# C11's two products added in memory by an accumulating DMA, the LoRA indices spread by TensorE, and h summed in wider operations

**Trace summary.** The page is one execution under the profiler, slowest core; times in us unless marked ns, Lnnn a source line. Parts: engine busy times, 40 slices in busy tenths (PEclk is TensorE's granted clock), DMA queues, the critical chain, the costliest instruction groups (busy, mean ns, idle before and its releaser), DMA issues.

```text
span 179.6 us, 2290 instructions
## 1 busy us (share of the span) xinstructions
PE 174.7 (97%) x852; PEld 137.8 (77%) x852; DVE 117.4 (65%) x151; ACT 73.2 (41%) x99; POOL 24.8 (14%) x28
## 2 busy tenths in 40 slices
PE   7999999999999999999999999999999999999992
PEld 5786786667886887888888778768788888888881
DVE  4777999999999999922381257099990275620023
ACT  3318529406529499252422021750520735326000
POOL 1074348284020000000003200000000000000000
PEclk9999999999999999999999999999999999999999
DMA  6899992462003060998068200015000000604106
GB/s 173 292 395 386 390 387 87 172 209 91 0 0 117 0 231 8 277 331 317 9 232 248 108 0 0 4 47 187 2 0 0 4 0 0 235 0 175 62 0 234
DMA packets 12779, 24.28 MB, mean 135 GB/s; under 512 B 1760, under 2 KB 1760, under 8 KB 12768
## 3 DMA queue, kind: packets, MB, share of 16 engines
q1 hardware_dynamic: 11808, 20.98, 33.4%
q0 software_dynamic: 960, 3.15, 5.0%
HBM read 15.74 MB, written 8.39 MB: 134 GB/s over the span
## 4 chain that ended last, share of the span: by engine, by line
PE 66%; DVE 19%; issue 5%; DMA 3%; ACT 3%; POOL 2%; SPq 1%; DVEq 0%; ACTq 0%
PE g L723 12%; PE g L719 12%; PE g L727 12%; PE h L719 8%; PE h L727 8%; PE h L723 8%; DVE x_lo L506 4%; DVE hq L583 3%; DMA w_raw<-w 3%; DVE w_lo L495 2%; PE h L732 2%; DVE w_raw L513 1%; DVE x_sb L547 1%; DVE fa L598 1%; DVE w_raw L518 1%
## 5 line engine op out<-in xcount | busy, mean ns | idle before, releaser
L332 ACT ACTIVATE x_hi<-x_sb 128x1024 fp32r<-128x1024 f32 (+1 forms) x32 | 30.3, 950 | 49.1 <-PE h L719 12.1
L506 DVE TENSOR_TENSOR x_lo<-x_sb,x_hi 128x1024 fp32r<-128x1024 f32 (+1 forms) x20 | 20.8, 1044 | 17.6 <-ACT x_hi L332 17.3
L719 PE MATMUL g<-x_hi,w_hi 128*128 128x512 f32 x96 | 31.5, 396 | 0.1
L727 PE MATMUL g<-x_hi,w_lo 128*128 128x512 f32 x96 | 30.6, 390 | 0.0
L506 DVE TENSOR_TENSOR x_over<-x_sb,x_hi 128x1024 fp32r<-128x1024 f32 x12 | 14.7, 1223 | 12.9 <-ACT x_hi L332 12.9
L719 PEld LDWEIGHTS g<-x_hi,w_hi 128*128 128x128 f32 x96 | 17.8, 188 | 5.6 <-issue 1.0
L723 PE MATMUL h<-x_lo,w_hi 128*128 128x512 f32 x64 | 20.8, 391 | 0.3 <-DVE x_lo L506 0.3
L719 PE MATMUL h<-x_hi,w_hi 128*128 128x512 f32 x64 | 21.0, 394 | 0.0
L727 PEld LDWEIGHTS g<-x_hi,w_lo 128*128 128x128 f32 x96 | 18.0, 188 | 3.8
L723 PE MATMUL g<-x_lo,w_hi 128*128 128x512 f32 x64 | 20.9, 392 | 0.0
L727 PE MATMUL h<-x_hi,w_lo 128*128 128x512 f32 x64 | 20.7, 390 | 0.0
(11 more groups left out here) (67 smaller groups left out, 239.3 us busy)
## 6 DMA issues: line engine op xcount, KB each, us to landing
x_sb<-x SPq DMA_DIRECT2D x32, 256.0 KB, 5.2
out<-fa SPq DMA_DIRECT2D x24, 256.0 KB, 2.2
w_raw<-w SPq DMA_DIRECT2D x16, 256.0 KB, 6.9
out<-fb SPq DMA_DIRECT2D x8, 256.0 KB, 2.0
a_raw<-lora_a,a_at POOLq DMA_INDIRECT x8, 3.5
b_raw<-lora_b,b_at POOLq DMA_INDIRECT x4, 6.2
idx_sb<-idx SPq DMA_DIRECT2D x1, 4.0 KB, 4.8
bias_sb<-bias SPq DMA_DIRECT2D x1, 4.0 KB, 10.6
```

The lines of the kernel that those rows point to most:

```text
L332: nc.scalar.activation(x_high(s, p, k), x_source(p, k), ACT.Copy).then_inc(x_hi_done[p], 1)
L506: nc.vector.tensor_tensor(x_low(s, p, k), x_source(p, k), x_high(s, p, k).bitcast(F32), ALU.subtract).then_inc(x_lo_done[p], 1)
L719: return nc.tensor.matmul(bank[j][:], w_high(p, k)[:, j * P:(j + 1) * P], x_high(s, p, k), start=start, stop=False, skip_group_check=p in ...
L727: return nc.tensor.matmul(bank[j][:], w_low(p, k)[:, j * P:(j + 1) * P], x_high(s, p, k), start=False, stop=(k == HALF - 1), skip_group_ch ...
```

**Starting point.**

- median of 3 runs: 180.74 us (180.59 to 180.82)
- the profiled execution's own time: 181.42 us
- its span in the profile: 179.6 us
- TensorE busy (matmul): 174.7 us, 97%
- VectorE busy: 117.4 us, 65%
- ScalarE busy: 73.2 us, 41%
- GpSimd busy: 24.8 us, 14%
- chain that ended last: PE 66%, DVE 19%, issue 5%, DMA 3%, ACT 3%, POOL 2%

**Reference program.**

```python
base_out = jnp.einsum('bti,oi->bto', x, W) + b          # x (8, 256, 1024) float32
A = lora_As[adapter_mapping]                            # (8, 1024, 16)
Bm = lora_Bs[adapter_mapping]                           # (8, 16, 1024)
lora_h = jnp.einsum('bti,bir->btr', x, A)
lora_out = jnp.einsum('btr,bro->bto', lora_h, Bm)
return x + base_out + lora_out * SCALING                # SCALING = 32 / 16
```

**Modification.** C11's two parts no longer meet on VectorE. The part from h is copied to fa and stored; when that store has landed, ScalarE copies the part from g, with the bias, to the same fa buffer (`f1`), and GpSimd's queue sends it with an accumulating DMA that adds it to what lies in memory (`add_c11`). `c11` is gone.

The indices are loaded as one row of 8 numbers from ScalarE's queue, turned to float32 by GpSimd, and spread over 128 partitions by a matmul with ones that stands ahead of the first product; the addresses of the gathers are made from that PSUM bank. The warm-up matmuls read a constant instead of a tile that VectorE cleared.

h is summed in halves: ScalarE reads two of the four groups in one operation of 64 partitions, VectorE adds the two others in one, and then two narrow additions join the rest.

The first tile of W is loaded in two halves on two queues and its high parts are made by ScalarE and VectorE in halves; the last tile of the output is added and stored in two halves on two queues. The order on ScalarE and VectorE in the first superchunk is changed, and the second low-rank product into h stands behind S3T3 instead of ahead of it.

```diff
+                    sp.wait_ge(h_read, 12 * s + j + 1)
                     store(2 * s, j, fa[:, j, :], fa_stored[j])
                 if s + 1 < SUPERS:
                     for k in range(HALF):
...
@@ -266,23 +287,25 @@
 
                         sp.wait_ge(ring_read, x_tile(s, S4B22, k) + 1)
                         load_x(s + 1, B22, k)
+            sp.wait_ge(h_read, 12 * SUPERS)
+            sp.dma_start(out[CHUNKS - 1, :, LAST:LAST + N // 2], fb[:, HALF - 1, FIRST]).then_inc(fb_stored[HALF - 1], 16)
             for j in range(HALF):
                 sp.wait_ge(fa_stored[j], SUPERS * 3 * 16)
-                sp.wait_ge(fb_stored[j], SUPERS * 16)
+                sp.wait_ge(c11_added[j], SUPERS * 16)
+                sp.wait_ge(fb_stored[j], SUPERS * 16 + (16 if j == HALF - 1 else 0))
 
...
+            def add_c11(s):
+                for j in range(HALF):
+
+                    pool.wait_ge(fa_stored[j], (s * 3 + 1) * 16)
+                    pool.wait_ge(g_read, 16 * s + j + 1)
+                    pool.dma_start(out[2 * s, :, j * N:(j + 1) * N], fa[:, j, :], accum_op=ALU.add
+                                   ).then_inc(c11_added[j], 16)
...
+            pool.wait_ge(idx_loaded, 16)
+            nc.gpsimd.tensor_copy(idx_f[:], idx_sb[:]).then_inc(idx_made, 1)
+            pool.wait_ge(at_made, 3)
+            gather_a(0, 0, 0)
+            gather_a(0, 0, 1)
+            pool.wait_ge(ident_made, 1)
+            add_identity_11(0)
+            gather_b(0, 0)
+            add_identity_11(1)
+            add_identity_11(2)
+            gather_a(0, 1, 0)
+            add_identity_11(3)
+            gather_a(0, 1, 1)
+            for k in range(HALF):
+                add_identity_22(k)
             gather_b(0, 1)
 
-            pool.wait_ge(hq_first, ROWS + 1)
+            pool.wait_ge(hw_first, 2)
             diff_b(0)
+            add_c11(0)
...
@@ -342,20 +388,18 @@
                 nc.scalar.activation(b_rows[:, c, :], b_raw[:], ACT.Copy, scale=sign[:, 0:1]).then_inc(b_signed, 1)
 
             def h_first(s, c):
-                act.wait_ge(hp_done, 2 * s + c + 1)
-                if 2 * s + c >= 1:
-                    act.wait_ge(hs_lo_done, ROWS * (2 * s + c))
-                for row in range(ROWS):
-                    rows, tokens = own(row)
-                    nc.scalar.activation(hq[rows, :], HP_BANK[c][0:Q, tokens], ACT.Copy, scale=SCALING
-                                         ).then_inc(hq_first, 1)
+                n = 2 * s + c
+                act.wait_ge(hp_done, n + 1)
+                if n >= 1:
+                    act.wait_ge(hq_added, ROWS * n)
+                nc.scalar.activation(hw[:], HP_BANK[c][0:2 * Q, :], ACT.Copy, scale=SCALING).then_inc(hw_first, 1)
 
...
-            def fh(s):
-                for j in range(HALF):
-                    act.wait_ge(h_done, 12 * s + j + 1)
-                    if s >= 1:
-                        act.wait_ge(fa_stored[j], s * 3 * 16)
-                    nc.scalar.activation(fa[:, j, :], h[j][:], ACT.Copy).then_inc(h_read, 1)
+            def fh(s, j):
+                act.wait_ge(h_done, 12 * s + j + 1)
+                if s >= 1:
+                    act.wait_ge(fa_stored[j], s * 3 * 16)
+                nc.scalar.activation(fa[:, j, :], h[j][:], ACT.Copy).then_inc(h_read, 1)
+
+            def f1(s):
+                for j in range(HALF):
+                    act.wait_ge(fa_stored[j], (s * 3 + 1) * 16)
+                    biased(s, j, fa, 16 * s + j + 1, j)
 
             def f2(s):
                 for j in range(HALF):
...
                 for j in range(HALF):
-                    act.wait_ge(fa_stored[j], (s * 3 + 1) * 16)
+                    act.wait_ge(c11_added[j], (s + 1) * 16)
                     biased(s, j, fa, 16 * s + 8 + j + 1, HALF + j)
 
             def c21(s):
...
+            act.dma_start(a12(0)[:, FIRST], w[0, HALF, :, FIRST]).then_inc(w_first_loaded, 16)
+            act.dma_start(idx_sb[:], idx).then_inc(idx_loaded, 16)
+            act.wait_ge(x_loaded[B21][0], 16)
+            nc.scalar.activation(x_high(0, A12B21, 0)[:, FIRST], x_source(A12B21, 0)[:, FIRST], ACT.Copy
+                                 ).then_inc(x_hi_done[A12B21], 1)
...
             act.wait_ge(s1_done, 1)
             high_w(S1T1, PAIRS[0])
+            fh(0, 0)
             act.wait_ge(t1_done, 1)
             high_x(0, S1T1, PAIRS[0])
             act.wait_ge(s1_done, 2)
             high_w(S1T1, PAIRS[1])
-            fh(0)
+            for j in range(1, HALF):
+                fh(0, j)
             act.wait_ge(t1_done, 2)
             high_x(0, S1T1, PAIRS[1])
             h_first(0, 1)
+            act.wait_ge(bias_loaded, 16)
+            f1(0)
+            act.wait_ge(s2_done, 1)
+            high_w(S2T2, PAIRS[0])
             act.wait_ge(t2_done, 1)
             high_x(0, S2T2, PAIRS[0])
-            act.wait_ge(s2_done, 1)
-            high_w(S2T2, PAIRS[0])
-            hs_high(0, 1)
+            act.wait_ge(s2_done, 2)
+            high_w(S2T2, PAIRS[1])
             act.wait_ge(t2_done, 2)
             high_x(0, S2T2, PAIRS[1])
-            act.wait_ge(s2_done, 2)
-            high_w(S2T2, PAIRS[1])
-            b_sign(0, 1)
+            hs_high(0, 1)
             act.wait_ge(t3_done, 1)
             high_x(0, S3T3, PAIRS[0])
             act.wait_ge(s3_done, 1)
             high_w(S3T3, PAIRS[0])
-            act.wait_ge(bias_loaded, 16)
             f2(0)
             act.wait_ge(t3_done, 2)
             high_x(0, S3T3, PAIRS[1])
             act.wait_ge(s3_done, 2)
             high_w(S3T3, PAIRS[1])
+            b_sign(0, 1)
             for i in range(2):
                 act.wait_ge(t4_done, i + 1)
...
                 b_sign(s, 1)
                 h_first(s, 1)
+                f1(s)
                 hs_high(s, 1)
...
                 c21(s)
+            act.wait_ge(h_read, 12 * SUPERS + 1)
+            act.dma_start(out[CHUNKS - 1, :, LAST + N // 2:LAST + N], fb[:, HALF - 1, SECOND]
+                          ).then_inc(fb_stored[HALF - 1], 16)
...
             def add_h(s, c):
-                c2 = 2 * s + c
-                dve.wait_ge(hp_done, c2 + 1)
-                for q in (1, 2, 3):
-                    for row in range(ROWS):
-                        rows, tokens = own(row)
-                        if q == 1:
-                            dve.wait_ge(hq_first, c2 * ROWS + row + 1)
-                        else:
-                            dve.wait_ge(hq_added, c2 * 6 + (q - 2) * ROWS + row + 1)
-                        nc.vector.scalar_tensor_tensor(out=hq[rows, :], in0=HP_BANK[c][q * Q:(q + 1) * Q, tokens],
-                                                       scalar=SCALING, in1=hq[rows, :], op0=ALU.mult, op1=ALU.add
-                                                       ).then_inc(hq_added, 1)
+
+                n = 2 * s + c
+                dve.wait_ge(hw_first, n + 1)
+                nc.vector.scalar_tensor_tensor(out=hw[:], in0=HP_BANK[c][2 * Q:4 * Q, :], scalar=SCALING, in1=hw[:],
+                                               op0=ALU.mult, op1=ALU.add).then_inc(hp_read, 1)
+                dve.wait_ge(hp_read, n + 1)
+                if n >= 1:
+                    dve.wait_ge(hs_lo_done, ROWS * n)
+                for row in range(ROWS):
+                    rows, tokens = own(row)
+                    nc.vector.tensor_tensor(hq[rows, :], hw[0:Q, tokens], hw[Q:2 * Q, tokens], ALU.add
+                                            ).then_inc(hq_added, 1)
 
...
-            def c11(s):
-                for j in range(HALF):
-                    dve.wait_ge(g_done, 16 * s + j + 1)
-                    dve.wait_ge(h_read, 12 * s + j + 1)
-                    nc.vector.scalar_tensor_tensor(out=fa[:, j, :], in0=g[j][:], scalar=bias_sb[:, j:j + 1],
-                                                   in1=fa[:, j, :], op0=ALU.add, op1=ALU.add).then_inc(g_read, 1)
-
             def c22(s):
...
             for k in range(HALF):
-                dve.wait_ge(w_loaded[1][k], 16)
-                nc.vector.tensor_copy(w_high(A12B21, k), a12(k)).then_inc(w_hi_done[A12B21], 1)
+                if k == 0:
+                    dve.wait_ge(w_first_loaded, 16)
+                    nc.vector.tensor_copy(w_high(A12B21, 0)[:, FIRST], a12(0)[:, FIRST]
+                                          ).then_inc(w_hi_done[A12B21], 1)
+                    dve.wait_ge(x_loaded[B21][0], 16)
+                    nc.vector.tensor_copy(x_high(0, A12B21, 0)[:, SECOND], x_source(A12B21, 0)[:, SECOND]
+                                          ).then_inc(x_first_done, 1)
+                    dve.wait_ge(w_loaded[1][0], 16)
+                    nc.vector.tensor_copy(w_high(A12B21, 0)[:, SECOND], a12(0)[:, SECOND]
+                                          ).then_inc(w_hi_done[A12B21], 1)
+                    dve.wait_ge(x_first_done, 1)
+                else:
+                    dve.wait_ge(w_loaded[1][k], 16)
```

(155 more changed lines are left out.)

13 lines of the change are left out of this document (6 added, 7 removed).

**Predicted.** The prediction took TensorE to bound the kernel; 1.6 us (waits), 0.25 us (start) and 0.2 us (tail) sum to about 2.05 us saved, so 178.7 us, range 177.6 to 180.2 us, with a 0.83 chance of faster.

**After the run.** Run time went down by 0.78%.

The changed kernel takes 179.62 us (median; 179.41 to 179.85) against 180.84 us before in the same comparison. The ratio is 0.9922, 95% interval [0.9901, 0.9943]: 1.4 us or 0.8% by the ratio, 1.2 us by the medians.

The account below looks back on a forecast made before the run.

Parts of the forecast that it names:

- only the waits of the first superchunk count: TensorE waits only in a few places, all in the first superchunk; from 60 us on it issues without a break.
- both the h additions and C11 hold S3T3 up: VectorE's queue: C11 additions (2.73 us) and six h additions (2.69 us) stand ahead of what S1T1 and S3T3 wait for.
- where I had estimated 1 us: VectorE in the first superchunk: an estimated 1 us of the six h additions goes each time h is summed.
- The size of the waits (1.6 us): TensorE, first superchunk: closing the waits and the smaller slips beside them was estimated to save 1.6 us.
- The named waits: TensorE: second h product 0.16 us, S1T1 0.32 us for x_lo, S3T3 0.72 us lost; 1.20 us together.
- small slips: TensorE: smaller slips visible beside the named waits, 0.4 us, bringing 1.20 us to 1.6 us.
- the 0.16 us that I priced there: TensorE: the second h product sits behind the copy of h for 0.16 us, counted as a wait to close.
- The gain at the start (0.25 us): Kernel start: the 20 warm-up products remain, so only about 0.25 us is gained, from the dropped memset.
- The tail (0.2 us): Kernel end: the 0.69 us last addition and its store are halved, an estimated gain of 0.2 us.
- the forecast 2.05 us: Whole kernel: 1.6 us of waits, 0.25 us at the start and 0.2 us at the tail, about 2.05 us saved.
- The accumulating DMA at no charge: C11's accumulating DMA: some 25 us pass before its buffer is wanted, so nothing was charged.
- The slower outcome: Index load lands late (4.8 us after issue) and accumulating stores delay ScalarE's reads of g: about 182.0 us; chance slower 0.09.

**Why the prediction was right in direction and range, and too large by 0.6 to 0.8 us.**

**The main cause: VectorE's 2.7 us for C11 in the first superchunk.** In that stretch VectorE forms S and T, splits operands and sums h; before the change it was busy for 42.9 of the 43.7 us from 18.3 to 62 us, and TensorE waited for what it made. C11's 2.73 us stood ahead of the low part that S1T1 needs and ahead of all that S3T3 needs; without them that low part began at 33.11 instead of 36.30 us, and ScalarE's copies of the g banks, which S3T3 waits for, at 52.92 instead of 55.54 us. VectorE was as busy as before in that stretch (42.9 us), only further on in its work. With the accumulating DMA alone put into the kernel before, the time was 179.52 us, a ratio of 0.9930 [0.9902, 0.9958], as with the whole change (179.62 us, 0.9922 [0.9901, 0.9943]). With C11 alone put back on VectorE in the changed kernel it was 180.39 us. With the accumulating DMA in the first superchunk only it was 179.19 us (0.9913 [0.9883, 0.9942]). In the traces of these kernels the way from the start of A11B11 to the last matmul is 155.36 us (accumulating DMA alone), 155.41 us (whole change), 156.51 us (C11 back) and 155.41 us (first superchunk only), and 157.69 us before.

**That only the waits of the first superchunk count: right.** The prediction priced TensorE's waits at S1T1 and S3T3 and the one at the second h product, and nothing in the second superchunk. All were gone after, and C11 on VectorE in the second superchunk cost nothing: with the accumulating DMA in the first superchunk only, the way of the products was 155.41 us, as with the whole change.

**That both the h additions and C11 hold S3T3 up: right, but relief from either is enough to free it.** The prediction put both ahead of S3T3 in VectorE's queue. S3T3's wait was gone with the accumulating DMA alone, under the old order with six h additions; and it was gone with C11 on VectorE under the new order with wide h sums (0.75 us less on VectorE each time, where I had estimated 1 us; no run tells the order and the sums apart). The wait that C11 on VectorE then made was at S2T2 (0.47 us for x_lo), a product that the prediction did not look at. So the new order and the wider sums, worth, with the rest of the change, 0.3 us without the accumulating DMA (ratio 0.9982 [0.9965, 0.9998]), are worth nothing that can be told on top of it.

**The size of the waits (1.6 us): 2.28 us in the trace, of which an estimated 1.83 us are the change's.** The named waits were 1.20 us and I added 0.4 us for small slips. The two traces differ by 2.28 us: 0.45 before S1T1, 0.64 in S1T1, 0.08 in S2T2, 0.89 in S3T3, 0.22 behind it. A view that lists a wait shows only the idle time between rows whose ends are modelled; the start times of the products give all of it. But the 0.45 us, at the second h product, lie ahead of C11's place on VectorE, and with the accumulating DMA alone they were gone as well, where the program up to there is that of the kernel before. So they belong, as far as these traces show, to the one execution that was read, and not to the change; the 0.16 us that I priced there are not shown to be the change's to save.

**The gain at the start (0.25 us): this term failed.** I took it that TensorE's first products follow the warm-up, and that a warm-up which need not wait for VectorE's memset starts everything 0.25 us earlier. In the changed kernel's trace the warm-up began 0.28 us earlier and the first product 0.49 us, but A11B11 0.40 us later, at 18.68 instead of 18.28 us. Two things stand in the way. The first h product, which lies between them, needs the last B11 tile of x, and that landed at 16.79 us, before at 15.80 us: the product began at 15.93 us, stood after 6 of its 32 matmul passes, and went on at 16.83 us. And the earlier first product is not there in every execution: over the five traces with the new start it began at 4.83, 5.34, 5.35, 5.65 and 5.65 us, over the three with the old at 5.04, 5.32 and 5.33 us. The same 20 warm-up products took 3.81 us in the changed kernel's trace and 4.42 us in this one, with the accumulating DMA in the first superchunk only, so that the first product came at 5.65 us:

```profile
0.78 4.42 PE L881 MATMUL g<-const-bfloat16-1.0 128*128 128x256 bf16 x20 [0.78 <-PEq L952]
...
5.65 1.56 PE L802 MATMUL h<-x_hi,w_hi 128*128 128x512 f32 x4
```

A11B11 began at 18.52 to 19.00 us with the new start and at 18.28 to 18.81 us with the old; with the old start put back into the changed kernel the time was 179.45 us (0.9928 [0.9907, 0.9949]), no different. What delays the tile is open. It landed at 16.34 to 16.95 us in the five traces with the new start, in which the first gather of A rows was issued at 6.86 to 7.46 us, and at 15.80, 15.86 and 16.46 us in the three with the old, in which that gather was issued at 9.63, 9.34 and 8.50 us. These early gathers are the nearest candidate, beside the loads' own rate (389 to 398 GB/s in the slices from 8.9 to 17.8 us of the changed kernel); no run moved them alone. With the gather of B rows and the two later gathers of A rows held back it landed at 16.64 us, inside that spread.

**The tail (0.2 us): 0.12 us in the span.** From the last matmul to the end of the span it is 3.51 us against 3.63 us: two halves of the addition take 0.75 us against 0.69 us whole, and the smaller stores give a little more back.

**What else is between the forecast 2.05 us and the measured 1.2 us (medians; 1.4 us by the ratio).** The execution that the rows were read from took 181.42 us, 0.6 us over the median of the kernel before, whose executions lie between 179.74 and 181.62 us; the 0.45 us above would be most of that. And 0.2 us more lies outside the profiled span after the change, in every execution (1.98 to 2.07 us against 1.77 to 1.94 us). The accumulating DMAs do not decide it: without them it was still 2.0 us, with all eight of them and the old start put back 1.8 us, as before, and with them alone in the kernel before 2.1 us. It is not explained. Without the 0.45 us the account closes, by an estimate from these rows: 1.83 us less in the products, 0.40 us more ahead of them, 0.12 us less behind them and 0.24 us more outside the span make 1.3 us. That the forecast came as near as it did is in part luck, for its errors run against each other: the waits were worth more than the 1.6 us, the start cost time instead of giving 0.25 us.

**The accumulating DMA at no charge: right.** Leaving the eight transfers out gave 179.51 us (0.9944 [0.9925, 0.9963]), not faster. In the first superchunk the four had landed by 46.2 us, and ScalarE wrote their buffer again only at 63.62 us. The Trainium skill, "DMA: Bandwidth & Descriptors", section "SDMA does more than copy", lists an elementwise ADD among the operations that the DMA engines do inside the data stream; the trace agrees, in that C11's sum appears on no compute engine. The copy it needs, 2.39 us on ScalarE, fell into idle time. The slower outcome that the prediction priced at 182.0 us did not come near: the index row, which it feared 4.8 us after its issue, was in use on GpSimd 2.9 us after it, and ScalarE's copies of g ahead of S3T3 began at 52.66 us, earlier than before.

**What to carry to other kernels.**

When one engine is late for TensorE through a whole stretch, count the work on it up to each product that needs it, not just at the waits that the profile names: closing one wait by reordering can open the next. Adding into memory by DMA takes a sum off the compute engines if its result isn't read again soon and another engine has the time for the copy. An earlier first product was worth nothing here, with a later one still waiting for its loads, so look at the next product's start before pricing it. And price waits from more than one execution where you can: one of the three waits that were priced here was not there in another execution whose code was the same up to that place.

**What the hardware showed.**

An accumulating store of 256 KB took 7.1 us (median, 4.0 to 8.4 us) from issue to landing, a plain store of the same size 2.6 us, in the changed kernel. The accumulating ones come in two groups of four, issued about 0.6 us apart: the first of each group landed after 4.0 and 4.3 us, the others after 6.2 to 8.4 us, so the median holds time spent behind one another:

```profile
out<-fa SPq DMA_DIRECT2D x24, 256.0 KB, 2.6
out<-fa POOLq DMA_DIRECT2D x8, 256.0 KB, 7.1
```

The eight moved 2.1 MB and raised the share of GpSimd's DMA queue from 5.4% to 13.6% of the 16 engines; the plain loads and stores of SyncE's queue moved 20.72 MB in 33.4%. By byte that is 2.4 times as much engine time (8.2% / 2.1 MB against 33.4% / 20.72 MB). The Trainium skill, "DMA: Bandwidth & Descriptors", section "Anatomy of one DMA — SWDGE (gpsimd) path", gives 2.0 us plus the bytes at 436 GB/s for a transfer from this queue; that would be an estimated 2.6 us for 256 KB, and the accumulating transfers here took nearly three times that in the median and 4.0 and 4.3 us where they were first in their group, so the measurement decides.
